# An eight-core attention and expert kernel: the sine of the rotation moves to GpSimd, two row operations move to ScalarE, and one weights load moves behind four key copies

## The chip, the cores and the metric

The kernel runs on the 8 cores of one Trainium2 chip. Each core computes 128 rows of the output (half of one of four sequences) and nothing is exchanged between cores. The metric is the device time in microseconds of the slowest core. Times inside an execution come from the hardware profiler, for one execution, counted from that core's first instruction.

## The reference, cut to what matters

Two layers, each an attention over a context and an expert feed-forward, all with residuals:

```python
x = x + L0_xattn(layernorm(x), ctx)          # keys and queries from ctx; x_m = xn @ softmax(q k^T)^T
x = x + L0_ffn(layernorm(x))                 # 8 experts, top 2, and a shared one
x = x + L1_xattn(layernorm(x), ctx, pos, pos)  # 32 heads of 8, axial rotation by cos/sin(pos * freq)
x = x + L1_ffn(layernorm(x))                 # 8 experts, top 2, and a shared one

# L0_xattn
query = ctx @ Wq.T + bq ; key = ctx @ Wk.T + bk
x_m = xn @ softmax(query @ key.T).T
# L1_xattn rotation
ang = pos[..., :, None] * freqs
out = stack([x1*cos(ang) - x2*sin(ang), x1*sin(ang) + x2*cos(ang)])
```

## The kernel before, in words

Everything is written by hand: each engine has one list of instructions, which it runs in the order of the code, and semaphores tie the lists together. `link` on VectorE or GpSimd makes an operation wait for the one before it on the same engine. `stirred(k, n)` puts n dummy matmuls on TensorE.

The stages in the order of time, with the names that the change touches:

- **Start.** SyncE issues nearly all loads from memory on one queue: `ctx_s` (context and first weights), `tok_s`, five slabs of the first feed-forward's weights `hid0_s`, `down0_s`, the second layer's weights `att_s`, `bout_s`, `w1_s`, `w2_s` (1280 KB each) and `b2_s`. ScalarE issues the small load of the rotation's angles (`ang_loaded`). `kz`, a block-sparse copy of the second attention's keys, is set to zero in two halves, one by VectorE and one by GpSimd (`KZ_CUT`).
- **First attention.** TensorE makes `Q0` and `K0` (L472, L473) from `ctx_s`. VectorE reduces the angles (L1080 to L1086), adds the query bias (`qT`, L1088), takes the statistics of x (L1090), adds the key bias (`kT`, L1092). TensorE makes the energies (L478), VectorE their maxima, ScalarE the exponentials (L830), and so on to `XM` (L490).
- **Rows of the second stage ("b").** VectorE adds `XM` to x (`xa`, L1115, with the sum of the row), makes minus the mean (`less_b`) and the normalised rows `xn["b"]` (L1119). TensorE transposes them (L453); ScalarE takes the high half of each value in fp16 (`turn_high`, L799), VectorE the low half, ScalarE the whole (`turn_rows`, L804).
- **First feed-forward.** Each slab of weights is split into a high fp16 part by ScalarE (L818 for the first slab in four pieces, L810 for the others) and a low one (L386, L391, mostly GpSimd). `hidden0(s)` (L520) multiplies slab s: high rows by high weights, high rows by low weights, low rows by high weights, for the gate and for the up part. Inside slab 0, between gate and up part, stands the router's product `gate0` (L458), which waits for `turn_rows`. `down0` (L548) follows.
- **Second attention.** GpSimd rotates the keys by `trig` (cos and sin, made by ScalarE at L824 from `ang`), TensorE transposes them (L561), ScalarE copies them to `kaT` (L875), and SyncE copies them within the core's memory to `kz` with 12 DMAs (L354), in three parts of four: groups 0 and 1, groups 2 and 3, groups 4 to 7. A part counts on `kz_ready[part]`. `natural(g)` (L626) multiplies the queries of group g by `kz`; group 0 waits for part 0, group 2 for part 1, group 4 for part 2. `max_turn`, `logits` (L652), `weights` (L926) and `values` (L668) follow in the order written.
- **Second feed-forward.** GpSimd splits `w1_s` and `w2_s` into high and low parts during the attention, TensorE multiplies, and one DMA stores the result.

Of the kernel before, what the change touches and what calls it, by code (L numbers as in the profile page):

```python
# [18 lines left out]
P = 128  # L19
# [22 lines left out]
PI_BELOW = 3.1415925  # L42
# [36 lines left out]
def xattn_moe_kernel(nc, ctx_in, tok_in, att_in, hid0_in, down0_in, w1_in, w2_in, b2_in, bout_in, out):  # L79
    with ExitStack() as ctx:  # L80
        def sb(name, *shape, dt=F32):
            return ctx.enter_context(nc.sbuf_tensor(name, list(shape), dt))
# [56 lines left out]
        ang, turns, trig = (sb(n, P, 3 * HD) for n in ("ang", "turns", "trig"))  # L139
# [7 lines left out]
        kz_words, KZ_CUT = kz[:].rearrange("p j g s -> p (j g s)").bitcast(F32), HG * G * S // 4  # L147
# [47 lines left out]
        ang_ready, trig_ready = sem("ang_ready"), sem("trig_ready")  # L195
# [127 lines left out]
        def _(sp):  # L323
# [20 lines left out]
            sp.dma_start(w2_s[:], w2_in.rearrange("(k p) n -> p k n", p=P)).then_inc(w2_loaded, 16)  # L344
# [15 lines left out]
        def _(pool):  # L360
# [13 lines left out]
            g.memset(kz_words[:, KZ_CUT:], 0.0).then_inc(kz_set, 1)  # L374
            pool.wait_ge(ang_ready, 1)
# [4 lines left out]
            g.memset(va[:, :, :, HD:HD + 1], 1.0).then_inc(slots_set, 1)  # L380

# [59 lines left out]
        def _(pe):  # L441
# [32 lines left out]
            stirred(5, 2)  # L474
# [29 lines left out]
            def hidden0(s):  # L504
                if s >= 2:
                    pe.wait_ge(act0_ready, s - 1)

                kinds = ((xnT_h, hid0_h, hid0_high[s], xnT_high["b"]), (xnT_h, hid0_l, hid0_low[s], None),
                         (xnT_l, hid0_h, None, xnT_low["b"]))
# [283 lines left out]
        def _(sc):  # L793
# [37 lines left out]
            turn("a", range(DC))  # L831
            sc.wait_ge(slab_loaded[0], 16)
            first_high(0, 0)
            sc.wait_ge(attT_psum, 1)
            copy(attT[:, 0], ATT_T[0]).then_inc(attT_ready[0], 1)
# [149 lines left out]
        def _(dve):  # L985
# [93 lines left out]
            dve.wait_ge(ang_loaded, 16)  # L1079
            link(v.tensor_tensor(ang[:], pos, freq, ALU.mult))  # L1080
            link(v.tensor_tensor(ang[:], ang[:], phase, ALU.add))
            link(v.tensor_scalar(turns[:], ang[:], 1.0 / (TWO_PI_HI + TWO_PI_LO), ROUND, ALU.mult, ALU.add))
            link(v.tensor_scalar(turns[:], turns[:], -ROUND, None, ALU.add))
            for part in (TWO_PI_HI, TWO_PI_LO):
                link(v.scalar_tensor_tensor(ang[:], turns[:], -part, ang[:], ALU.mult, ALU.add))
            v.tensor_scalar(ang[:], ang[:], PI_BELOW, -PI_BELOW, ALU.min, ALU.max).then_inc(ang_ready, 1)  # L1086
# [4 lines left out]
            dve.wait_ge(qk0_psum, 2)  # L1091
            v.tensor_scalar(kT0[:], K0, bk, None, ALU.add).then_inc(k0_ready, 1)  # L1092
# [19 lines left out]
            link(v.tensor_scalar(narrow_b[:], rstd["a"][:], rstd["a"][:, 0:1], -0.5, ALU.mult, ALU.mult))  # L1112
            link(v.tensor_scalar(narrow_eps_b[:], narrow_b[:], EPS, None, ALU.mult))
# [4 lines left out]
            link(v.tensor_scalar(less_b[:], sum_b[:], -1.0 / D, None, ALU.mult))  # L1118
# [221 lines left out]
```

## Time and profile before

| | |
|---|---|
| median of 3 runs | 77.22 us (75.72, 77.22, 77.4) |
| the profiled execution | 75.2 us |
| its span on the slowest core (core 6) | 73.4 us (the cores: 72.7 to 73.4) |
| busy: TensorE, VectorE, ScalarE, GpSimd | 63.6, 49.6, 42.6, 47.7 us |
| chain that ended last, by engine | TensorE 63%, VectorE 15%, DMA 9%, ScalarE 4% |

The span runs from the first to the last instruction of a core; the 1.8 us between it and the execution's time lie outside the instructions. Busy time of TensorE holds dummy matmuls too, so the chain, which says what each step waited for, tells more than the busy times.

### The profile page before, as it was taken

To read this page: it belongs to the slowest core of one execution; us is meant where nothing else is said; L and a number is where in the kernel's file an instruction comes from. 1 tells how busy PE (TensorE), PEld (TensorE's weight loads), DVE (VectorE), ACT (ScalarE), POOL (GpSimd) and SP (SyncE) were. 2 spreads that over 40 slices of the span, in tenths; PEclk is the share of its full clock that TensorE was granted. 3 is DMA by queue.
4 is the path that set the end of the run, shared out by engine and by line. 5 is a ranking of instruction groups with operands and counts; after the bars stand their busy time and mean duration, and the time that the engine had idled before them with its cause. 6 is when DMAs were issued, how large, how long until landed. Compare 5 with 4: busy or idle time off the path is not lost.

```text
span 73.4 us, 1593 instructions; the slowest of 8 cores (72.7 to 73.4 us)
## 1 busy us (share of the span) xinstructions
PE 63.6 (87%) x548; PEld 41.8 (57%) x548; DVE 49.6 (68%) x164; ACT 42.6 (58%) x107; POOL 47.7 (65%) x65
## 2 busy tenths in 40 slices
PE   2983899399999999999898789999999888999950
PEld 1250445137766768988573246766666334996730
DVE  3649788988888955403783998777825178879720
ACT  3407689099979432522972368678973581697300
POOL 7607539999994999850307989999999700045700
PEclk9999999999999999999999999999999999999999
DMA  0799999999999997996542230000000000000002
GB/s 0 240 193 248 285 305 311 340 292 295 369 291 264 200 244 215 278 293 229 205 149 59 69 96 9 0 0 0 0 9 0 0 0 0 9 0 4 0 0 71
DMA packets 5706, 10.23 MB, mean 139 GB/s; under 512 B 601, under 2 KB 4290, under 8 KB 5698
## 3 DMA queue, kind: packets, MB, share of 16 engines
q1 hardware_dynamic: 5554, 10.09, 47.3%
q8 instruction: 4, 0.07, 0.3%
q10 hardware_dynamic: 144, 0.04, 0.2%
q14 instruction: 4, 0.03, 0.2%
HBM read 9.47 MB, written 0.13 MB: 131 GB/s over the span
## 4 chain that ended last, share of the span: by engine, by line
PE 63%; DVE 15%; DMA 9%; ACT 4%; issue 3%; SPq 2%; DVEq 0%
PE bank L520 12%; PE bank L548 8%; PE bank L668 6%; PE bank L652 6%; DMA tok_s<-in_tok 5%; PE bank L626 4%; DMA kz<-kaT 4%; PE bank L275 3%; PE bank L277 3%; PE bank L276 3%; SPq L354 2%; PE bank L680 2%; PE bank L535 2%; PE bank L690 2%; DVE xn_b L1119 1%
## 5 line engine op out<-in xcount | busy, mean ns | idle before, releaser
L447 PE MATMUL bank<-stir 128*128 128x512 f16 x35 | 10.7, 422 | 1.3 <-POOL stir L370 1.3
L926 ACT ACTIVATE hid_h<-bank 128x512 f32<-128x512 f32 x16 | 9.6, 604 | 2.4 <-PE bank L652 2.2
L413 POOL TENSOR_TENSOR w_l<-w_s,w_h 128x1280 f16<-128x1280 f32 x4 | 10.5, 2618 | 0.3
L391 POOL TENSOR_TENSOR hid_l<-hid_s,hid_h 128x768 f16<-128x768 f32 (+1 forms) x6 | 9.2, 1557 | 1.1 <-ACT hid_h L810 1.1
L1197 DVE TENSOR_REDUCE qa<-bank 128x4 f16<-128x1024 f32 x7 | 8.5, 1229 | 1.3 <-PE bank L626 1.3
L438 POOL TENSOR_TENSOR hid_l<-hid_l 128x128 f16<-128x128 f32 (+1 forms) x6 | 3.3, 561 | 8.1 <-ACT hid_l L966 6.8
L548 PE MATMUL bank<-down_s,act0T 128*128 128x256 f32 (+1 forms) x28 | 6.7, 379 | 0.0
L810 ACT CAST hid_h<-hid_s 128x768 f16<-128x768 f32 (+1 forms) x8 | 6.0, 783 | 0.0
L447 PEld LDWEIGHTS bank<-stir 128*128 128x128 f16 x35 | 3.5, 105 | 4.2 <-POOL stir L370 1.3
L652 PE MATMUL bank<-qmT,kz 128*128 128x128 f16 x60 | 5.2, 219 | 0.4 <-ACT qmT L920 0.3
L652 PEld LDWEIGHTS bank<-qmT,kz 128*128 128x128 f16 x60 | 4.0, 98 | 2.3 <-ACT qmT L920 1.0
L548 PEld LDWEIGHTS bank<-down_s,act0T 128*128 128x128 f32 (+1 forms) x28 | 5.0, 190 | 0.5
L668 PE MATMUL bank<-hid_h,va 128*32 128x128 f32 x128 | 5.2, 279 | 0.0
L386 POOL TENSOR_TENSOR hid_l<-hid_s,hid_h 128x384 f16<-128x384 f32 x4 | 3.6, 913 | 2.2 <-ACT hid_h L818 2.2
L860 ACT ACTIVATE half<-bank,half_factor 128x384 f32<-128x384 f32 (+1 forms) x5 | 2.8, 561 | 3.7 <-PE bank L520 3.7
L626 PE MATMUL bank<-kz,qT 128*128 128x512 f16 x16 | 4.6, 381 | 0.2 <-DMA kz<-kaT 0.2
L520 PE MATMUL bank<-hid_h,xnT_h_b 128*128 128x384 f16 (+1 forms) x20 | 4.6, 312 | 0.1
L520 PE MATMUL bank<-hid_h,xnT_l_b 128*128 128x384 f16 (+1 forms) x20 | 4.6, 313 | 0.0
L520 PE MATMUL bank<-hid_l,xnT_h_b 128*128 128x384 f16 (+1 forms) x20 | 4.6, 312 | 0.0
L1041 DVE SCALAR_TENSOR_TENSOR both<-half,bank 128x384 f32<-128x384 f32 (+1 forms) x5 | 2.6, 518 | 2.6 <-ACT half L860 2.6
L275 PE MATMUL bank<-xnT_h_c,w_h 128*128 128x128 f16 x20 | 3.6, 219 | 0.3 <-DVE xnT_l_c L1029 0.3
L408 POOL CAST w_h<-w_s 128x1280 f16<-128x1280 f32 x3 | 3.7, 1250 | 0.0
(234 smaller groups left out, 162.6 us busy)
## 6 DMA issues: line engine op xcount, KB each, us to landing
hid_s<-in_hid SPq DMA_DIRECT2D x4, 768.0 KB, 10.2
w_s<-in_w SPq DMA_DIRECT2D x2, 1280.0 KB, 18.2
down_s<-in_down SPq DMA_DIRECT2D x1, 896.0 KB, 17.5
down_s<-in_down SPq DMA_DIRECT2D x1, 768.0 KB, 16.1
att_s<-in_att SPq DMA_DIRECT2D x1, 517.0 KB, 11.6
hid_s<-in_hid SPq DMA_DIRECT2D x1, 448.0 KB, 14.7
ctx_s<-in_ctx SPq DMA_DIRECT2D x1, 257.0 KB, 3.5
att_s<-in_att SPq DMA_DIRECT2D x1, 256.0 KB, 11.3
```

The costliest lines, as they stand in the source:

```text
L275: nc.tensor.matmul(to, ah, bh, start=first, stop=False)
L391: g.tensor_tensor(hid0_l[:, part], hid0_s[:, part], hid0_h[:, part], ALU.subtract).then_inc(hid0_low[s], 1)
L413: g.tensor_tensor(rest_of, src, high, ALU.subtract).then_inc(low, 1)
L447: mm(bank[:, k, 0:512], stir[:, 0:P], stir[:], start=True, stop=True)
L520: last = mm(place, rows["b"][:, c * P:(c + 1) * P], part, start=(kind == 0 and c == 0), stop=(kind == len(kinds) - 1 and c == DC - 1))
L548: last = mm(Y0, act0T[0:m, c], down0_s[0:m, c], start=(c == 0), stop=(c == NC0 - 1))
L626: last = mm(natural_place(g)[:, 2 * k:2 * k + 2], qT1[:, g], kz[:, 2 * k:2 * k + 2, g], start=True, stop=True)
L652: last = mm(logits_place(i)[:, j, t], kz[0:deep, 2 * k + j, g, t * P:(t + 1) * P], rows, start=True, stop=True)
L668: last = mm(place[r, at:at + P], va[:, t, HG * g + j], wT[:, (2 * g + j // 2) % WRING, j % 2, t], start=(t == 0), stop=(t == KT - 1))
L810: copy(hid0_h[:, piece0(s, k)], hid0_s[:, piece0(s, k)]).then_inc(hid0_high[s], 1)
L926: act(wT[:, i % WRING].rearrange("p j t q -> p (j t q)"), logits_place(i).rearrange("p j t q -> p (j t q)"), ACT.Exp, scale=SCALE).then_in ...
L1197: v.tensor_reduce(qa[:, HG * g:HG * (g + 1), MAXROW], natural_place(g), X, ALU.max, negate=True).then_inc(nmax_ready, 1)
```

## The change

Three things change, and a few orders with them.

- **Sine.** VectorE no longer reduces the angles and ScalarE no longer calls Sin (nor loads its table). GpSimd does both on 128x24 values: 8 operations of reduction and 13 of a polynomial, 21 in all, each waiting for the one before it. To make room GpSimd no longer zeroes a part of `kz`; VectorE takes three quarters of it, ScalarE one quarter (two operations of 512 words).
- **Key bias and second stage's rows.** `kT` is now made by ScalarE (an Identity with bias), and so is `xn["b"]` (an Identity with scale and bias). `less_b` is multiplied by `rstd` in the same VectorE operation as before; the two operations `narrow_b`, `narrow_eps_b` stand behind it instead of ahead of `xa`.
- **Last second weights load.** The DMA of `w2_s` is issued behind the four key copies of part 0, and so ahead of those of parts 1 and 2.
- Orders: ScalarE's copy of `attT` goes ahead of the first weights piece, `turn_high("b")` ahead of both pieces of slab 1; TensorE issues one dummy matmul less ahead of the energies; from slab 1 on, `hidden0` multiplies the low weights last.

```diff
@@ sync
-            sp.dma_start(w2_s[:], w2_in.rearrange("(k p) n -> p k n", p=P)).then_inc(w2_loaded, 16)
...
                 for j in range(HG):
                     r = slice(SLOT * j, SLOT * (j + 1))
                     sp.dma_start(kz[r, j, gs], kaT[r, gs]).then_inc(kz_ready[part], 16)
+                if part == 0:
+                    sp.dma_start(w2_s[:], w2_in.rearrange("(k p) n -> p k n", p=P)).then_inc(w2_loaded, 16)
@@ gpsimd
-            g.memset(kz_words[:, KZ_CUT:], 0.0).then_inc(kz_set, 1)
-            pool.wait_ge(ang_ready, 1)
...
+            pool.wait_ge(ang_loaded, 16)
+            link(g.tensor_tensor(ang[:], pos, freq, ALU.mult))
+            link(g.tensor_tensor(ang[:], ang[:], phase, ALU.add))
+            link(g.tensor_scalar(turns[:], ang[:], 1.0 / (TWO_PI_HI + TWO_PI_LO), ROUND, ALU.mult, ALU.add))
+            link(g.tensor_scalar(turns[:], turns[:], 1.0, -ROUND, ALU.mult, ALU.add))
+            for part in (TWO_PI_HI, TWO_PI_LO):
+                link(g.tensor_scalar(square[:], turns[:], -part, 0.0, ALU.mult, ALU.add))
+                link(g.tensor_tensor(ang[:], ang[:], square[:], ALU.add))
+            link(g.tensor_tensor(square[:], ang[:], ang[:], ALU.mult))
+            link(g.tensor_scalar(series[:], square[:], SINE[-1], SINE[-2], ALU.mult, ALU.add))
+            for term in reversed(SINE[:-2]):
+                link(g.tensor_tensor(series[:], series[:], square[:], ALU.mult))
+                link(g.tensor_scalar(series[:], series[:], 1.0, term, ALU.mult, ALU.add))
+            g.tensor_tensor(trig[:], series[:], ang[:], ALU.mult).then_inc(trig_ready, 1)
@@ tensor
-            stirred(5, 2)
+            stirred(5, 1)
             pe.wait_ge(q0_ready, 1)
             pe.wait_ge(k0_ready, 1)
...
-                kinds = ((xnT_h, hid0_h, hid0_high[s], xnT_high["b"]), (xnT_h, hid0_l, hid0_low[s], None),
-                         (xnT_l, hid0_h, None, xnT_low["b"]))
+                kinds = [(xnT_h, hid0_h, hid0_high[s], xnT_high["b"]), (xnT_l, hid0_h, None, xnT_low["b"])]
+                kinds.insert(1 if s == 0 else 2, (xnT_h, hid0_l, hid0_low[s], None))
@@ scalar
-            act(spare[:, 1:2], spare[:, 0:1], ACT.Sin)
-            sc.wait_ge(ang_ready, 1)
-            act(trig[:], ang[:], ACT.Sin).then_inc(trig_ready, 1)
             act(spare[:, 2:3], spare[:, 0:1], ACT.Exp)
+            sc.wait_ge(stir_set, 1)
+            for lo in range(KZ_CUT, HG * G * S // 2, 512):
+                last = nc.scalar.mul(kz_words[:, lo:lo + 512], stir[:], 0.0)
+            last.then_inc(kz_set, 1)
+            sc.wait_ge(ctx_loaded, 16)
+            sc.wait_ge(qk0_psum, 2)
+            act(kT0[:], K0, ACT.Identity, bias=bk).then_inc(k0_ready, 1)
...
+            sc.wait_ge(less_b_ready, 1)
+            act(xn["b"][:], xa[:], ACT.Identity, scale=rstd["a"][:, 0:1], bias=less_b[:]).then_inc(xn_ready["b"], 1)
             first_high(1, 1)
+
+            turn_high("b")
             split0(1, 0)
-
-            turn_high("b")
             split0(1, 1)
             turn_rows("b")
@@ vector
-            dve.wait_ge(ang_loaded, 16)
-            link(v.tensor_tensor(ang[:], pos, freq, ALU.mult))
...
-            v.tensor_scalar(ang[:], ang[:], PI_BELOW, -PI_BELOW, ALU.min, ALU.max).then_inc(ang_ready, 1)
             dve.wait_ge(qk0_psum, 1)
             v.tensor_scalar(qT0[:], Q0, bq, None, ALU.add).then_inc(q0_ready, 1)
             dve.wait_ge(tok_loaded, 16)
             link(v.bn_stats(stats["a"][:], x))
-            dve.wait_ge(qk0_psum, 2)
-            v.tensor_scalar(kT0[:], K0, bk, None, ALU.add).then_inc(k0_ready, 1)
...
-            link(v.tensor_scalar(less_b[:], sum_b[:], -1.0 / D, None, ALU.mult))
-            v.tensor_scalar(xn["b"][:], xa[:], less_b[:, 0:1], rstd["a"][:, 0:1], ALU.add, ALU.mult).then_inc(xn_ready["b"], 1)
+            v.tensor_scalar(less_b[:], sum_b[:], -1.0 / D, rstd["a"][:, 0:1], ALU.mult, ALU.mult).then_inc(less_b_ready, 1)
```

ScalarE, from the start of the first attention to the first pieces of slab 2, before (`hid_h<-hid_s 128x384` is a piece of slab 0, `128x768` one of a later slab; names in brackets are the semaphores waited for):

```order
L827 CAST ident<-tok_s 128x128 [waits tok_loaded]
L830 ACTIVATE att,sum<-bank,nmax 128x256 [waits nmax0_ready] x2
L815 COPY xnT_a<-bank 128x128 [waits xnT_psum_a] x2
L818 CAST hid_h<-hid_s 128x384 [waits slab_loaded0]
L835 COPY attT<-bank 128x256 [waits attT_psum]
L818 CAST hid_h<-hid_s 128x384 x3
L810 CAST hid_h<-hid_s 128x768 [waits slab_loaded1]
L799 CAST xnT_h_b<-bank 128x128 [waits xnT_psum_b] x2
L810 CAST hid_h<-hid_s 128x768
L804 COPY xnT_b<-bank 128x128 [waits xnT_low_b] x2
```

The same place in the changed kernel:

```order
L845 ACTIVATE kT<-bank,ctx_s 128x256 [waits qk0_psum,ctx_loaded]
L847 CAST ident<-tok_s 128x128 [waits tok_loaded]
L850 ACTIVATE att,sum<-bank,nmax 128x256 [waits nmax0_ready] x2
L831 COPY xnT_a<-bank 128x128 [waits xnT_psum_a] x2
L853 COPY attT<-bank 128x256 [waits attT_psum]
L834 CAST hid_h<-hid_s 128x384 [waits slab_loaded0]
L834 CAST hid_h<-hid_s 128x384 x2
L859 ACTIVATE xn_b<-xa,less_b,rstd_a 128x256 [waits less_b_ready]
L834 CAST hid_h<-hid_s 128x384
L815 CAST xnT_h_b<-bank 128x128 [waits xnT_psum_b] x2
L826 CAST hid_h<-hid_s 128x768 [waits slab_loaded1]
L826 CAST hid_h<-hid_s 128x768
```

`kT` and `xn_b` are new on ScalarE, and both pieces of slab 1 now stand between `turn_high` and `turn_rows`, where one stood.

SyncE's queue, its last loads and the key copies, before:

```order
L343 DMA w_s<-in_w 128x2x1280
L344 DMA w_s<-in_w 128x10x256
L345 DMA b_s<-in_b 9x256
L354 DMA kz<-kaT 32x512 [waits kaT_ready,kz_set,slots_set]
L354 DMA kz<-kaT 32x512 x3
L354 DMA kz<-kaT 32x512 [waits kaT_ready]
L354 DMA kz<-kaT 32x512 x3
L354 DMA kz<-kaT 32x1024 [waits kaT_ready]
```

The same in the changed kernel:

```order
L344 DMA w_s<-in_w 128x2x1280
L345 DMA b_s<-in_b 9x256
L354 DMA kz<-kaT 32x512 [waits kaT_ready,kz_set,slots_set]
L354 DMA kz<-kaT 32x512 x3
L356 DMA w_s<-in_w 128x10x256
L354 DMA kz<-kaT 32x512 [waits kaT_ready]
L354 DMA kz<-kaT 32x512 x3
L354 DMA kz<-kaT 32x1024 [waits kaT_ready]
```

The 1280 KB load `w_s<-in_w 128x10x256` now stands between the key copies of part 0 and those of part 1.

## Rows read from the trace of the kernel before

**Rows 1.** The page: the chain that ended last, by engine.

```profile
PE 63%; DVE 15%; DMA 9%; ACT 4%; issue 3%; SPq 2%; DVEq 0%
```

**Rows 2.** The chain in order of time, first attention (start us, us, what).

```profile
4.43 0.20 DVE ang L1080
...
6.66 0.49 DVE kT L1092
...
7.29 0.69 PE bank L478 x2
```

**Rows 3.** The timeline there (start us, us, engine line operation out<-in).

```profile
5.09 0.59 PE L473 MATMUL bank<-ctx_s 128*128 128x256 f32 x2
...
8.53 0.47 ACT L830 ACTIVATE att<-bank,nmax 128x256 f32<-128x256 f32 x1 [0.66 <-DVE nmax L1101]
```

**Rows 4.** The chain, second stage's rows to the router's product.

```profile
12.19 0.22 DVE narrow_b L1112
...
12.62 0.50 DVE xa L1115 x2
...
13.34 1.00 DVE xn_b L1119
...
16.30 0.61 PE bank L458 x4
```

**Rows 5.** The timeline there: TensorE's `XM`, ScalarE, slab 2's first product.

```profile
11.18 1.10 PE L490 MATMUL bank<-attT,xnT_a 128*128 128x256 f32 x4
...
14.75 0.43 ACT L799 CAST xnT_h_b<-bank 128x128 f16<-128x128 f32 x2 [1.75 <-PE bank L453]
...
15.07 0.85 ACT L810 CAST hid_h<-hid_s 128x768 f16<-128x768 f32 x1
...
15.80 0.45 ACT L804 COPY xnT_b<-bank 128x128 f32<-128x128 f32 x2
...
21.75 0.49 PE L520 MATMUL bank<-hid_h,xnT_h_b 128*128 128x384 f16 x2
```

**Rows 6.** GpSimd's groups by shape (xcount, busy us, mean ns, idle before).

```profile
L391 POOL TENSOR_TENSOR hid_l<-hid_s,hid_h 128x768 f16<-128x768 f32 x5 | 8.1, 1656 | 0.2 <-ACT hid_h L810 0.2
L386 POOL TENSOR_TENSOR hid_l<-hid_s,hid_h 128x384 f16<-128x384 f32 x4 | 3.6, 913 | 2.2 <-ACT hid_h L818 2.2
...
L417 POOL TENSOR_TENSOR gate_h<-tok_s,zero 128x16 f16<-128x16 f32 x1 | 0.2, 214 | 0.0
```

**Rows 7.** The chain, key copies to the second attention.

```profile
37.05 2.67 DMA kz<-kaT
...
39.85 0.60 PE bank L626 x2
...
43.07 0.40 PE bank L652 x4
```

**Rows 8.** The timeline: SyncE's issues, ScalarE's query copy, group 2's product.

```profile
19.45 2.53 SPq L344 DMA_DIRECT2D w_s<-in_w  x1
...
35.16 7.55 SPq L354 DMA_DIRECT2D kz<-kaT  x12
...
39.22 0.37 ACT L913 COPY qT<-bank 128x256 f16<-128x256 f16 x1 [0.77 <-PE bank L606]
...
42.22 0.59 PE L626 MATMUL bank<-kz,qT 128*128 128x512 f16 x2
```

**Rows 9.** Loads of `w_s` (two), then the key copies (twelve): issue to landing.

```profile
DMA to landing us min/median/max: 16.8/18.2/19.6
```

```profile
DMA to landing us min/median/max: 1.9/2.1/2.7
```

**Rows 10.** The chain on core 7.

```profile
35.85 3.22 DMA kz<-kaT
```

**Rows 11.** Windows: length, busy (x) of PE, PEld, DVE, ACT, POOL, clock, DMA, GB/s.

```profile
18.00:20.00 2.00, 2.00 (x12) 1.53 (x11) 1.74 (x12) 1.96 (x5) 2.00 (x2) 1.00 1.04 359
...
22.00:24.00 2.00, 2.00 (x15) 1.33 (x14) 1.75 (x5) 2.00 (x5) 1.02 (x2) 1.00 0.98 264
```

More of the change, by code:

```diff
@@ L41 @@
 ROUND = 12582912.0
-PI_BELOW = 3.1415925
+SINE = (0.9999999945096758, -0.166666645823956, 0.008333310398718903, -0.00019840155583442413,
+        2.752945823667613e-06, -2.46770033782151e-08, 1.3451587066448667e-10)
 GUESS = float(0x5f3759df - (1 << 30) - (1 << 22))
@@ L137, in xattn_moe_kernel @@
         act0T = sb("act0T", P, NC0, P)
-        ang, turns, trig = (sb(n, P, 3 * HD) for n in ("ang", "turns", "trig"))
+        ang, turns, square, series, trig = (sb(n, P, 3 * HD) for n in ("ang", "turns", "square", "series", "trig"))
         k_s = sb("k_s", P, KT, D)
@@ L146, in xattn_moe_kernel @@
         qT1, qmT, qmT_half = sb("qT1", P, G, P, dt=F16), sb("qmT", P, G, P, dt=F16), sb("qmT_half", HG // 2 * SLOT, P, dt=F16)
-        kz_words, KZ_CUT = kz[:].rearrange("p j g s -> p (j g s)").bitcast(F32), HG * G * S // 4
+        kz_words, KZ_CUT = kz[:].rearrange("p j g s -> p (j g s)").bitcast(F32), 3 * HG * G * S // 8
         WRING = 4
@@ L193, in xattn_moe_kernel @@
                              "xb_ready"))
-        ang_ready, trig_ready = sem("ang_ready"), sem("trig_ready")
+        trig_ready, less_b_ready = sem("trig_ready"), sem("less_b_ready")
         sum_q_ready, square_q_ready = sem("sum_q_ready"), sem("square_q_ready")
@@ L831, in _ @@
             turn("a", range(DC))
+            sc.wait_ge(attT_psum, 1)
+            copy(attT[:, 0], ATT_T[0]).then_inc(attT_ready[0], 1)
             sc.wait_ge(slab_loaded[0], 16)
             first_high(0, 0)
-            sc.wait_ge(attT_psum, 1)
-            copy(attT[:, 0], ATT_T[0]).then_inc(attT_ready[0], 1)
             first_high(0, 1)
             first_high(1, 0)
+            sc.wait_ge(less_b_ready, 1)
+            act(xn["b"][:], xa[:], ACT.Identity, scale=rstd["a"][:, 0:1], bias=less_b[:]).then_inc(xn_ready["b"], 1)
             first_high(1, 1)
+            turn_high("b")
             split0(1, 0)
-            turn_high("b")
             split0(1, 1)
@@ L1078, in _ @@
             v.memset(kz_words[:, 0:KZ_CUT], 0.0).then_inc(kz_set, 1)
-            dve.wait_ge(ang_loaded, 16)
-            link(v.tensor_tensor(ang[:], pos, freq, ALU.mult))
[L1081 to L1085, printed above, removed]
-            v.tensor_scalar(ang[:], ang[:], PI_BELOW, -PI_BELOW, ALU.min, ALU.max).then_inc(ang_ready, 1)
             dve.wait_ge(qk0_psum, 1)
@@ L1111, in _ @@
                 apart_step("a", rstd["a"])
+            dve.wait_ge(xm_psum, 1)
+            link(v.scalar_tensor_tensor(xa[:], XM, rstd["a"][:, 0:1], x, ALU.mult, ALU.add, accum_out=sum_b[:]))
+            v.tensor_scalar(less_b[:], sum_b[:], -1.0 / D, rstd["a"][:, 0:1], ALU.mult, ALU.mult).then_inc(less_b_ready, 1)
             link(v.tensor_scalar(narrow_b[:], rstd["a"][:], rstd["a"][:, 0:1], -0.5, ALU.mult, ALU.mult))
             link(v.tensor_scalar(narrow_eps_b[:], narrow_b[:], EPS, None, ALU.mult))
-            dve.wait_ge(xm_psum, 1)
-            link(v.scalar_tensor_tensor(xa[:], XM, rstd["a"][:, 0:1], x, ALU.mult, ALU.add, accum_out=sum_b[:]))
-            link(v.tensor_scalar(less_b[:], sum_b[:], -1.0 / D, None, ALU.mult))
-            v.tensor_scalar(xn["b"][:], xa[:], less_b[:, 0:1], rstd["a"][:, 0:1], ALU.add, ALU.mult).then_inc(xn_ready["b"], 1)
             moments("b", xa[:])
```

## The prediction

> **What bounds the kernel now.** I read the page first: a span of 73.4 us in an execution of 75.2 us (the table above), and a chain that is 63% TensorE, 15% VectorE and 9% DMA [rows 1]. TensorE from 16.3 us on is nearly back to back, so a change gains only what it takes off the stretches in which TensorE waits. Then the chain in order of time, which names three: VectorE's list before the energies, angles first, then query bias, statistics, key bias [rows 2]; the second stage's rows on VectorE [rows 4]; and the key copies, whose last one, issued at 37.05, lands 2.67 us later and lets `natural(0)` begin at 39.85 [rows 7]. The change touches all three. Last I read the timeline of the engines that are handed the work.
>
> **The start, step by step.** K0 is finished at 5.68 (5.09 + 0.59) [rows 3], but VectorE reaches the key bias only at 6.66 and ends it at 7.15; the energies start at 7.29, 0.14 later [rows 2]. In the changed kernel VectorE has zeroed its part of `kz` long before and takes the query bias as soon as Q0 is there, and ScalarE takes K0 at 5.72. The nearest row for its cost is the exponential of the same 128x256 shape from the same memory with a bias per row, 0.47 us [rows 3]; I take 0.45. That is 6.17, and the energies start at about 6.32. **Gain 0.97 us.** Both ScalarE pieces of `kz` lie in the time in which it waits for K0 anyway, since one table load goes.
>
> The Trainium skill (ScalarE: Activation LUTs, "What ACT_TABLE_LOAD costs") gives 280 ns plus 0.833 ns a column for an operation with a bias per row, an estimate of 0.49 us here; the gain would be 0.93 by it.
>
> **The second stage's rows.** All shifts by 0.97 up to `XM` (11.18 + 1.10 = 12.28 [rows 5], now 11.31). VectorE began `xa` at 12.62, because two `narrow` operations stood ahead from 12.19 [rows 4]; they now stand behind, where the wait for TensorE's transposes covers them (without that cover, 0.43 us). `xa` starts at 11.36, which is 1.26 early. From `xa` to the start of `xn_b` it was 0.72 (13.34 - 12.62); the same here, plus 0.05 to cross engines, is 12.13. On VectorE `xn_b` took 1.00 us [rows 4]. On ScalarE I take 0.47 again [rows 3], so 12.60: TensorE's transposes start **1.74 us early**.
>
> **What is late next.** This is not kept. TensorE's list meets `gate0` (L458) within slab 0, which waits for `turn_rows`. On ScalarE `turn_high` started at 14.75, one piece of slab 1 stood between at a pitch of 0.73 (15.07 to 15.80), and `turn_rows` started at 15.80 [rows 5]. Now `turn_high` starts at about 13.01 but two pieces stand between: 13.01 + 0.32 + 2 x 0.73 = 14.79 against 15.80. So `gate0`, at 16.30 before [rows 4], comes at 15.3, and **1.0 us** is what goes into the long back to back stretch. The later ScalarE work is shifted by the same 1.0.
>
> **The sine on GpSimd.** Its memsets end by about 4 us, the angles land at 4.43 [rows 2], and 21 dependent operations follow. The nearest row is a 128x16 operation of 0.21 us [rows 6]; 24 columns give some 0.22, and with 0.08 to pass from one to the next 0.30, or 6.3 us: done at 10.7. Bounds: 0.2 (the operation without a hand-over) and 0.45, that is 8.6 and 13.9. GpSimd began the first low weights at 10.46 before and has then four pieces of 0.91 and five of 1.66 [rows 6]. Counting from 10.7 with the pieces overlapping a little (0.88 and 1.61 from start to start), slab 2 is ready at 20.7 (slab 1 has more room). TensorE began slab 2 at 21.75 [rows 5], now 20.75, and with the low weights last it wants them two pairs of products later, at about 21.4. So the sine costs nothing, with 0.7 us to spare.
>
> The Trainium skill (GPSIMD Engine Reference, "Elementwise - side-by-side cycle accounting") measures an elementwise operation as 1.96 times slower on GpSimd; a rule against this change, taken up below.
>
> **The key copies.** SyncE issues them at 0.63 us (7.55 for twelve, 35.16 on) [rows 8]. The `w2` load, issued at 19.45, took 19.6 us, the longer of the two loads, to land, 39.05, while copies land in as little as 1.9 us [rows 8, 9]; the last of part 0 took 2.67, and on core 7, where it was issued earlier, at 35.85, it took 3.22 [rows 10]. So a copy stands behind what the same queue was given earlier. With `w2` left ahead, the copies would land at 39.7 however early they were issued, and the 1.0 us would be lost here. With `w2` out of the way they land at 36.05 + 2.0 = 38.05, and the other input decides: the query copy ended at 39.59 (39.22 + 0.37) [rows 8], now 38.6. `natural(0)` starts at 38.66: **1.19 us early**.
>
> **What `w2` costs in its new place.** It is issued at 37.68 - 1.0 = 36.68, and then come part 1's copies. By the same reading they stand behind its 1.31 MB. Moved at 359 GB/s or at 264 GB/s [rows 11] that is 3.65 or 5.0 us, and 1.9 us pass from an issue to a landing [rows 9], so `w2` is done between 42.2 and 43.6, and part 1 some 0.3 later. All cores load then, but with nothing else in their queues, so I take the fast end: part 1 at 42.9. `natural(2)` was at 42.22 [rows 8] and could now be at 41.03. TensorE waits nearly 2 us: it starts at 43.04, takes 0.43, and the next `logits` comes at 43.47, where it was at 43.07 [rows 7]. From there TensorE is back to back again and nothing is given back. **Net +0.4 us** (0.0 to +1.5); the 1.2 us gained are spent here. Part 2 is issued by 43 and wanted two groups later: it fits. GpSimd needs `w2` only after `w1`, some 7 us after this place.
>
> The Trainium skill (DMA: Bandwidth & Descriptors, "Queues, rings and completion order") says that each DMA engine consumes descriptors in ring order, and that a semaphore's increment lands only behind all that engine's earlier writes; that is the rule against this place of `w2`, and the late copies of core 7 agree with it.
>
> **Sum.** Start -0.97, second stage -0.77, `turn_rows` +0.74, key copies' part 0 -0.19, part 1 behind `w2` +1.59: +0.4 us, or 75.6 us against the profiled 75.2. The runs shown have 75.72 as their lowest and 77.22 as their median, 0.5 and 2.0 above the profiled one. I add 0.5 and forecast **76.1 us**.
>
> **Rivals.**
> 1. *Part 1 is not held by `w2`*: the copies slip in between, or `w2` is quicker than its bytes say. For it: copies of part 0 mostly landed within 2.7 us with `w2` on its way [rows 9]. Against it: core 7 [rows 10]. Then the 1.19 stay: 74.0 by the profile, 74.5 as forecast. 0.2; a further 0.5 somewhere would make it faster than 2%.
> 2. *`w2` holds more.* Slower than before, by one wait: at 264 GB/s, and with an issue as long as in the trace, 2.53 us instead of some 0.75 [rows 8], part 1 lands at 43.9 and part 2 after 46. `logits` comes at 44.5 and group 4 late again: +1.6, 77.3 as forecast. It decides from a landing of part 1 past 44. 0.18.
> 3. *The sine is too slow.* At 0.44 for each operation it ends at 13.7, slab 2's low parts come at 23.7 where 21.4 is wanted, and the gain of 1.0 turns to a loss of 1.3 at the end of the feed-forward; as the copies are then later too, `w2` loses as much again as forecast: +2.7 in all, 78.4. It decides from 0.33 an operation. 0.07. The skill's rule above (1.96 times the 0.20 us that VectorE took for the same operation [rows 2]) is close to this case.
> 4. *ScalarE does not take its new work in time*, and the change doesn't do what it says: `turn_rows` keeps its old time. Then every time of the key copies is 1.0 later than forecast, `logits` too: +1.4, 77.1. 0.05.
>
> The forecast itself has 0.5.
>
> **Range and chances.** From rival 1 to the dear end of rival 2, with the spread of the median between 0.5 and 2.0 above the profile: 74.3 to 77.7. What a measurement can tell from no change is about 2%, 1.5 us. Faster by more: half of rival 1 and a little of the rest, 0.12. Slower by more: rival 2, rival 3, less their mild ends, 0.2. The rest, 0.68, is within it.
>
> **What would show it.** Energies near 6.3; the transposes of `xn_b` near 12.6; `gate0` near 15.3 with a wait for `xnT_b`; `trig` done near 10.7; no wait of TensorE for low weights; `natural(0)` near 38.7; then TensorE idle for nearly 2 us ahead of group 2, released by a `kz` copy. Wrong would be: no wait there, a wait for `hid_l` in slabs 1 or 2, or a granted clock below 1.00, which is what all rows shown have [rows 11], behind the wait.

## The result, and the profile after

The changed kernel takes **82.84 us** (median of 4 runs, 82.36 to 83.2) where the kernel before takes 76.47 (median of 4, 75.33 to 77.4): **1.089 of the time before, 95% interval 1.079 to 1.099**. The forecast was 76.1, its range ended at 77.7. The medians here and below are over all executions; the ratios leave out those in which one die was slowed, so a ratio need not be the quotient of two medians, and on the chip of four of the runs below (long rows, dummies in the wait, the control, the first run of rows ahead) they leave one execution of the kernel before out of thirteen, so those ratios are weak.

The profiled execution took 82.36 us, its slowest core, core 3, 80.6 us. First the view by core (span, mean granted clock):

```profile
core 3: 80.6 us, clock 0.958
...
core 6: 77.0 us, clock 0.956
core 7: 79.7 us, clock 0.957
```

All eight lost (77.0 to 80.6 us; 72.7 to 73.4 before), and all have a mean clock of 0.956 to 0.958, where it was 0.998 to 1.000 before. What ended last, by engine, answers to [rows 1]:

```profile
PE 71%; issue 8%; ACT 7%; DVE 6%; DMA 5%; DVEq 0%; ACTq 0%
```

The new entry is "issue". The chain of core 3 in order of time (start us, us, what) says where it is, and answers to [rows 2, 4, 7]:

```profile
4.63 1.22 PE bank L488 x2
...
6.81 0.48 ACT kT L845
...
7.43 2.05 PE bank L494 x4
...
13.46 0.50 DVE xa L1125 x2
...
14.24 0.60 ACT xn_b L859
...
17.54 0.50 PE bank L474 x3
...
40.88 0.62 PE bank L642 x2
...
43.43 4.93 issue
48.36 1.01 PE bank L642 x2
```

`natural(2)` (L642, the second place), wanted at 43.43, starts at 48.36. TensorE stands for 4.93 us, and two products of the same shape as those that took 0.62 at 40.88 then take 1.01. "Issue" means that the profile names nothing that the engine waited for. But the last copy of part 1, for which the code has `natural(2)` wait, was issued at 42.65 and landed 5.61 us later, at 48.27, just ahead of 48.36. Core 6, the quickest, has the same stretches:

```profile
6.00 0.68 PE bank L494 x2
...
11.90 0.60 ACT xn_b L859
...
14.81 0.34 ACT xnT_b L820 x2
...
15.20 0.61 PE bank L474 x4
...
38.54 0.62 PE bank L642 x2
...
41.09 3.39 issue
44.48 1.01 PE bank L642 x2
```

What SyncE did at that place on core 3 (timeline of its queue: start, us, what), and what its engines saw (columns as in [rows 11]); both answer to [rows 8, 11]:

```profile
36.40 2.43 SPq L354 DMA_DIRECT2D kz<-kaT  x4
38.87 0.57 SPq L356 DMA_DIRECT2D w_s<-in_w  x1
39.49 6.22 SPq L354 DMA_DIRECT2D kz<-kaT  x8
```

```profile
40.00:41.00 1.00, 0.97 (x7) 0.35 (x6) 0.22 (x1) 0.37 (x1) 0.92 (x4) 1.00 0.00 0
...
42.00:43.00 1.00, 0.59 (x6) 0.35 (x7) 1.00 (x3) 0.44 (x2) 0.92 (x4) 1.00 1.01 306
...
45.00:46.00 1.00, 0.00 (x0) 0.00 (x0) 0.00 (x0) 0.00 (x0) 1.00 (x1) 0.50 1.08 381
...
47.00:48.00 1.00, 0.00 (x0) 0.00 (x0) 0.00 (x0) 0.00 (x0) 1.00 (x2) 0.50 0.43 96
...
49.00:52.00 3.00, 3.00 (x25) 2.17 (x27) 1.94 (x3) 1.12 (x3) 3.00 (x2) 0.56 0.02 5
52.00:55.00 3.00, 3.00 (x54) 2.03 (x52) 2.36 (x3) 2.21 (x7) 2.92 (x2) 1.00 0.00 0
```

The DMA engines move nothing at first, then 267 to 381 GB/s from 42 to 47 us; VectorE and ScalarE are as idle as TensorE; and the granted clock falls to 0.50 (1.2 GHz) while TensorE stands, and is back at 1.00 (2.4 GHz) only by 52 us, though TensorE has been busy since 48.4. From issue to landing on core 3, `w2` first, then the twelve copies; before, [rows 9] had the copies at 1.9 to 2.7:

```profile
DMA to landing us min/median/max: 8.5/8.5/8.5
```

```profile
DMA to landing us min/median/max: 1.8/4.1/7.5
```

The stages side by side (us of each core's own start):

| | before, core 6 | forecast | after, core 6 | after, core 3 |
|---|---|---|---|---|
| energies | 7.29 | 6.32 | 6.00 | 7.43 |
| `gate0` | 16.30 | 15.3 | 15.20 | 17.54 |
| `natural(0)` | 39.85 | 38.66 | 38.54 | 40.88 |
| `natural(2)` | 42.22 | 43.04 | 44.48 | 48.36 |
| end | 73.4 | 73.8 | 77.0 | 80.6 |

On core 6 the forecast holds within 0.3 us up to `natural(0)`. The loss comes behind it.

### The profile page after: what moved, and what is told of

It reads as the page before. It is cut to its first block, busy times and chain, and to the rows that moved or that the text cites. A ratio compares the mean times of both kernels' runs of the same rounds, so it can differ in the third digit from the quotient of the medians.

```text
span 80.6 us, 1603 instructions; the slowest of 8 cores (77.0 to 80.6 us)
## 1 busy us (share of the span) xinstructions
PE 67.1 (83%) x547; PEld 43.8 (54%) x547; DVE 48.7 (60%) x155; ACT 42.9 (53%) x108; POOL 51.2 (64%) x85
## 2 busy tenths in 40 slices
DMA packets 5705, 10.22 MB, mean 127 GB/s; under 512 B 601, under 2 KB 4290, under 8 KB 5698
## 4 chain that ended last, share of the span: by engine, by line
PE 71%; issue 8%; ACT 7%; DVE 6%; DMA 5%; DVEq 0%; ACTq 0%
PE bank L536 10%; PE bank L564 8%; PE bank L684 6%; PE bank L642 6%; PE bank L668 6%; DMA ctx_s<-in_ctx 5%; PE bank L463 4%; PE bank L276 3%; PE bank L494 3%; PE bank L278 2%; PE bank L277 2%; PE bank L612 2%; PE bank L696 2%; PE bank L551 2%; ACT hid_h L826 2%
## 5 line engine op out<-in xcount | busy, mean ns | idle before, releaser
L463 PE MATMUL bank<-stir 128*128 128x512 f16 x34 | 11.3, 446 | 1.3 <-POOL stir L372 1.3
L407 POOL TENSOR_TENSOR hid_l<-hid_s,hid_h 128x768 f16<-128x768 f32 (+1 forms) x6 | 9.7, 1656 | 0.3 <-ACT hid_h L826 0.3
L642 PE MATMUL bank<-kz,qT 128*128 128x512 f16 x16 | 5.5, 443 | 5.0 <-issue 4.9
L668 PE MATMUL bank<-qmT,kz 128*128 128x128 f16 x60 | 5.7, 233 | 0.1
L668 PEld LDWEIGHTS bank<-qmT,kz 128*128 128x128 f16 x60 | 4.6, 106 | 2.0 <-issue 0.8
L942 ACT COPY qmT<-bank 128x128 f16<-128x128 f16 x8 | 2.1, 261 | 5.9 <-PE bank L654 5.9
L642 PEld LDWEIGHTS bank<-kz,qT 128*128 128x128 f16 x16 | 1.2, 105 | 6.6 <-issue 5.8
```

Source lines behind the costliest of these rows:

```text
L407: g.tensor_tensor(hid0_l[:, part], hid0_s[:, part], hid0_h[:, part], ALU.subtract).then_inc(hid0_low[s], 1)
L463: mm(bank[:, k, 0:512], stir[:, 0:P], stir[:], start=True, stop=True)
L642: last = mm(natural_place(g)[:, 2 * k:2 * k + 2], qT1[:, g], kz[:, 2 * k:2 * k + 2, g], start=True, stop=True)
L668: last = mm(logits_place(i)[:, j, t], kz[0:deep, 2 * k + j, g, t * P:(t + 1) * P], rows, start=True, stop=True)
```

## The experiments

**`w2` alone, both ways.** First the changed kernel with only the `w2` load back where it stood, ahead of `b2` and of all copies.

```diff
+            sp.dma_start(w2_s[:], w2_in.rearrange("(k p) n -> p k n", p=P)).then_inc(w2_loaded, 16)
             sp.dma_start(b2_s[:], b2_in).then_inc(b2_loaded, 16)
...
-                if part == 0:
-                    sp.dma_start(w2_s[:], w2_in.rearrange("(k p) n -> p k n", p=P)).then_inc(w2_loaded, 16)
```

> The changed kernel with the load of w2_s back where it was, ahead of b2_s; all else as changed. Theory (queue order: part 1 of the key copies stands behind w2_s in SyncE's queue, and TensorE's clock falls while it waits): no long wait ahead of group 2, granted clock 1.00 from about 10 us on, part 0 lands near 39 as before, so span 72.9 to 73.9, time 75 to 76. Rival (the sine, ScalarE's new work or the cold start of the clock make the loss): still 79 or more.

Measured: 78.01 us against 76.21 before it on the same chip, ratio 1.009 (1.002 to 1.015). The loss of 9% is gone, and nothing is seen of the 1 us that the rest was to gain. The chain of core 3 shows one reason:

```profile
36.80 3.50 DMA kz<-kaT
...
40.43 0.60 PE bank L641 x2
```

A copy of part 0 takes 3.50 us behind `w2`, and `natural(0)` is at 40.43. The other cores differ: this copy took 1.9 to 5.4 us, and on three of the eight `natural(0)` did not wait for it. This is the step of the prediction by which the copies do not land earlier, however early they are issued, while `w2` is ahead.

Then the kernel before, with only `w2` moved to where the change puts it.

```diff
-            sp.dma_start(w2_s[:], w2_in.rearrange("(k p) n -> p k n", p=P)).then_inc(w2_loaded, 16)
             sp.dma_start(b2_s[:], b2_in).then_inc(b2_loaded, 16)
...
+                if part == 0:
+                    sp.dma_start(w2_s[:], w2_in.rearrange("(k p) n -> p k n", p=P)).then_inc(w2_loaded, 16)
```

> The kernel before with nothing changed but the place of the w2_s load, behind the four copies of part 0. Theory (queue order): w2_s is issued near 37.7 and lands 7 to 9 us later, part 1 some 0.8 behind; TensorE waits 3.5 to 5 us ahead of group 2 and its clock falls to half for about 7 us; span 78 to 81. Rival (it takes the earlier start of the changed kernel to do harm, because w1_s or the other core of a pair is still loading): under 76.

Measured: 82.83 us, ratio 1.088 (1.079 to 1.096). This one line makes the whole loss; neither the sine nor the key bias nor the second stage's rows is needed for it. The chain of its core 6:

```profile
41.83 6.07 issue
47.90 1.01 PE bank L627 x2
```

**`w2` behind all copies.** The changed kernel, with the load behind the twelfth copy.

```diff
-                if part == 0:
-                    sp.dma_start(w2_s[:], w2_in.rearrange("(k p) n -> p k n", p=P)).then_inc(w2_loaded, 16)
+            sp.dma_start(w2_s[:], w2_in.rearrange("(k p) n -> p k n", p=P)).then_inc(w2_loaded, 16)
             sp.wait_ge(y_ready, 1)
```

> The changed kernel with w2_s issued behind all twelve key copies. Theory (queue order): part 1 lands 1.9 to 2.1 us after its issue, no wait ahead of group 2, clock stays at 1.00; w2_s is issued near 42 and lands near 50, where GpSimd begins with it at about 50 and has 6 us of room; span 72.2 to 73.0, time 74 to 75, the gain of 1.0 that was forecast for the first stages. Rival (w2_s slows whatever runs beside it, or GpSimd's splits come too late): over 75.

Measured: 76.04 us, ratio 0.999 (0.994 to 1.003). The wait ahead of `natural(2)` and the low clock are gone on all cores, so it is the copies behind `w2` that made them. The view by core:

```profile
core 3: 74.6 us, clock 1.000
...
core 6: 72.0 us, clock 1.000
```

The quickest core, core 6, ends 5 us earlier than in the changed kernel (77.0); on the slowest, core 3, the start was late, as in the changed kernel. Core 7 (73.8) had another wait, taken up below.

**Is it the order within SyncE's queue?** The prediction had said that a copy stands behind what the same queue was given earlier. So `w2` went to ScalarE's queue, behind the last piece of `kaT`.

```diff
-                if part == 0:
-                    sp.dma_start(w2_s[:], w2_in.rearrange("(k p) n -> p k n", p=P)).then_inc(w2_loaded, 16)
...
             take_keys(2)
+            sc.dma_start(w2_s[:], w2_in.rearrange("(k p) n -> p k n", p=P)).then_inc(w2_loaded, 16)
```

> The changed kernel with w2_s issued at about the same time, behind the third copy to kaT, but from ScalarE's queue instead of SyncE's. Theory (order within one queue): the key copies pass w2_s; part 1 lands within 3 us of its issue, the wait ahead of group 2 is under 1 us, span 72.5 to 74. Rival (the 16 DMA engines or the memory are busy with w2_s, whatever queue it is in): part 1 lands at 43 to 47 as in the changed kernel, the clock falls, span 77 to 80.

Measured: 82.65 us, ratio 1.086 (1.069 to 1.102). The copies have SyncE's queue to themselves and are held all the same, now part 0 too, on the chain of core 6:

```profile
36.87 7.55 DMA kz<-kaT
44.42 0.14 issue
44.56 1.87 PE bank L640 x4
```

The view of the DMA queues from 41 to 42 us on that core (packets, MB, share of 16 engines; q10 is ScalarE's queue with `w2`, q1 SyncE's with the copies):

```profile
q10 hardware_dynamic: 318, 0.33, 99.1%
q1 hardware_dynamic: 15, 0.01, 2.7%
```

So it does not take the order within SyncE's queue to hold the copies; whether that order adds to it where both stand in one queue, this run cannot say. The Trainium skill (DMA: Bandwidth & Descriptors, "Issuing engines are not separate DMA queues") says that DMAs of all issuing engines run on the same 16 engines; the trace agrees, as the two shares above add up to the whole of these engines' time.

The copies do pass, but one at a time. The same view from 40.0 to 41.5 us, then from 41.5 to 42.3:

```profile
q10 hardware_dynamic: 428, 0.44, 95.5%
q1 hardware_dynamic: 48, 0.03, 6.7%
```

```profile
q10 hardware_dynamic: 287, 0.29, 103.1%
```

The 48 packets are one copy (32 rows and 16 small writes). It was issued at 35.60, ahead of `w2` (35.63), and landed only at 41.79; then none passes against 287 rows of `w2`, though seven more copies had been issued by 41.5. The same page ("Queues, rings and completion order") says that each engine takes turns between the queues for which it has work, a packet of descriptors at a time. The trace fits such turns if a turn of `w2` is long and one of the copies short: by count of the packets some 450 to 550 of its 1280 rows run ahead of the second copy and some 600 to 700 more ahead of the third, on all eight cores. What sets the length of a turn is open; no run varied it.

**Is it `w2`'s many short rows?** The changed kernel, with the host's layout of `w2` such that each partition has one row of 10 KB.

```diff
-                    sp.dma_start(w2_s[:], w2_in.rearrange("(k p) n -> p k n", p=P)).then_inc(w2_loaded, 16)
+                    sp.dma_start(w2_s[:].rearrange("p k n -> p (k n)"), w2_in).then_inc(w2_loaded, 16)
```

> The changed kernel with w2 laid out in memory so that each of the 128 partitions reads one row of 10 KB, where it read ten rows of 1 KB; same bytes, same place in the queue. Theory A (what holds part 1 is the number of rows that have to be set up and moved, 1280 of them): w2_s lands some 5 us after its issue instead of 7 to 9, the later cores of each pair do not start 3 us late, part 1 lands near 42, time 77 to 79. Theory B (bytes alone): landing and time stay as in the changed kernel, 82 to 83.

Measured: 82.21 us, ratio 1.057 (1.042 to 1.072), against a kernel before that took 77.36 on that chip. Core 6 has 4553 DMA packets, where core 3 of the changed kernel has 5705, and still:

```profile
46.74 1.01 PE L642 MATMUL bank<-kz,qT 128*128 128x512 f16 x2 [4.74 <-issue]
```

`w2` took 8.4 us to land there. Over the eight cores TensorE waits 3.0 to 4.8 us, 4.0 in the mean, where the changed kernel has 3.4 to 5.6 and 4.4: the form of the rows is a small part of the wait at most.

**Is it `w2`'s bytes?** The first half of `w2` stays where the change put the load, the second goes behind all copies.

```diff
                 if part == 0:
-                    sp.dma_start(w2_s[:], w2_in.rearrange("(k p) n -> p k n", p=P)).then_inc(w2_loaded, 16)
+                    sp.dma_start(w2_s[:, :NC1 // 2], w2_in[:NC1 // 2 * P].rearrange("(k p) n -> p k n", p=P)).then_inc(w2_loaded, 16)
+            sp.dma_start(w2_s[:, NC1 // 2:], w2_in[NC1 // 2 * P:].rearrange("(k p) n -> p k n", p=P)).then_inc(w2_rest, 16)
             sp.wait_ge(y_ready, 1)
```

> The changed kernel with w2 in two halves: the first half stays where the change put it, behind the four copies of part 0, the second half goes behind all twelve copies. If the copies of part 1 are held because the DMA engines work w2's bytes off first, half the bytes are worth about half the hold: the changed kernel took 7 to 9 us from w2's issue to its landing, of which about 2 are start-up, so the first half lands 4.5 to 6 us behind its issue, part 1 about 1 us after it (near 42 on the quick cores, 44 to 45 on the others), natural(2) starts 2 to 3 us earlier than 44.5 to 48.4, and the time is 79 to 80.5 us. If the hold is a fixed one (any bulk transfer in that place delays the copies alike), natural(2) stays at 44.5 to 48 and the time at 82 to 83 us.

Measured: 79.38 us, ratio 1.048 (1.037 to 1.060). The idle time of TensorE ahead of `natural(2)` is 1.03 to 2.84 us, 1.90 in the mean of eight cores, where the changed kernel has 3.38 to 5.55, 4.44 in the mean. Half the bytes, a little under half the wait. Core 5, the slowest, in its chain:

```profile
41.77 2.80 issue
```

and the landing of the half on core 6, against 7.0 us for the whole there:

```profile
DMA to landing us min/median/max: 5.3/5.3/5.3
```

**What does the clock cost?** The changed kernel with 20 dummy matmuls of TensorE in the wait, ahead of group 2.

```diff
+                if g == 2:
+                    pe.wait_ge(nmax_ready, 2)
+                    stirred(0, 20)
```

> The changed kernel with 20 dummy matmuls on TensorE in the long wait ahead of group 2 (4.3 us at full clock). Theory (part of the loss is the clock, which falls to half in that wait and stays there for 6.8 us): the granted clock stays at 1.00, the wait ends as late as before on the slowest cores, and the time falls by 1.0 to 1.3 us, to 81.2 to 81.8. Rival (the wait is all of the loss and the half clock hides behind other engines): no change within 0.3 us, or slower because the dummies end after the copies on the quicker cores.

Measured: 82.69 us over 5 executions (81.19 to 84.89), without a ratio. The profile answers the question. Core 3 in windows, and its timeline:

```profile
44.00:46.00 2.00, 2.00 (x11) 0.78 (x8) 0.00 (x0) 0.00 (x0) 2.00 (x2) 1.00 0.41 101
```

```profile
46.28 0.60 PE L645 MATMUL bank<-kz,qT 128*128 128x512 f16 x2
```

The clock stays at 1.00, the two products take 0.60, and from `natural(2)` to the end of core 3 it is 77.3 - 46.28 = 31.0 us, as before (73.4 - 42.22 = 31.2 on core 6); in the changed kernel it is 80.6 - 48.36 = 32.2. So the half clock costs **1.2 us** on this core. On all eight this stretch is 31.0 to 31.2 us with dummies and 32.1 to 32.8 in the changed kernel, 1.4 more in the mean; the wait is the rest of the loss. The median did not follow: `natural(2)` came no earlier, at 46.3 to 48.4 on the eight cores, on core 6 because the dummies themselves lasted until 46.65, 1.1 us past the landing of part 1.

**What a late `w2` does.** As a control, the kernel before with `w2` behind all its copies.

```diff
-            sp.dma_start(w2_s[:], w2_in.rearrange("(k p) n -> p k n", p=P)).then_inc(w2_loaded, 16)
...
+            sp.dma_start(w2_s[:], w2_in.rearrange("(k p) n -> p k n", p=P)).then_inc(w2_loaded, 16)
             sp.wait_ge(y_ready, 1)
```

> The kernel before with w2_s issued behind all twelve key copies: the control for the version of the changed kernel with the same place of w2_s, whose ratio to the kernel before was 0.999. If the sine, the key bias and the second stage's rows gain the 1.0 us that was forecast, this one is slower than that version by that, 1.01 to 1.02 against the kernel before. If they gain nothing on the slowest core, both are alike, 1.00.

Measured: 79.8 us, ratio 1.034 (1.018 to 1.051), where the changed kernel with `w2` in this place had 0.999 on another chip. By the expectation this is slower because it lacks the rest of the change; but 1.034 is more than the 1.01 to 1.02 expected, and a stop on single cores is part of it. What the rest gains stays open. On core 4, the slowest (77.4), TensorE stops amid a row of equal products, on nothing that the trace names:

```profile
51.07 0.33 PE L652 MATMUL bank<-qmT,kz 128*128 128x128 f16 x3
53.65 0.22 PE L652 MATMUL bank<-qmT,kz 128*128 128x128 f16 x1 [2.25 <-issue]
```

Two more things are late there. GpSimd waits for `w_s`, and the DMA view of 50.5 to 52.5 us has a load of instructions (q8), which in the other cores of this run came by 48.1:

```profile
POOL w_h L408 <- DMA w_s<-in_w: 2.5, 1, 2.5
```

```profile
q8 instruction: 1, 0.02, 3.1%
```

**Rows ahead of the second piece of slab 1.** The prediction had `turn_rows` behind two pieces of slab 1. Here, with `w2` behind all copies, ScalarE does `turn_rows` after the first.

```diff
             split0(1, 0)
-            split0(1, 1)
             turn_rows("b")
+            split0(1, 1)
```

> The changed kernel with w2_s behind all key copies, and turn_rows of the second stage ahead of the second piece of slab 1 on ScalarE. Theory (the router's product waits for ScalarE's two pieces): gate0 comes 0.7 us earlier, at 14.4 to 15.2 on the quicker cores, and the time is 0.5 to 0.7 us under that version's 76.04, 75.3 to 75.6. Rival (slab 1's high weights or GpSimd's low ones are late then, or the slowest core is set by something else): no change.

Measured: 77.57 us against 77.36 before it on that chip, ratio 0.989 (0.981 to 0.998). Since the interval nearly reaches 1, the same kernel ran again on another chip:

> The kernel of e8 again, unchanged, beside the kernel before and the two that build on it, on another chip. e8 gave 0.989 of the kernel before with an interval of 0.981 to 0.998. If the gain is real, it comes out again at 0.98 to 0.995; if it was the chip of that job, the ratio is 0.995 to 1.005, as in e3.

Measured: 76.13 us against 76.39, ratio 0.997 (0.992 to 1.003). `gate0` does come without a wait (at 15.13 on core 2 of the first of the two runs, energies at 6.67 there; 8.46 later, where core 6 of the changed kernel has 9.20), but a gain in time over `w2` behind all copies is not established.

**Seven dummies at the start.** This was to cover the late context on cores like core 3.

```diff
             pe.wait_ge(stir_set, 1)
-            stirred(5, 6)
+            stirred(5, 7)
```

> The kernel of e8 (w2 behind all copies, rows ahead of the second piece of slab 1) with seven dummy matmuls instead of six ahead of Q0. Theory: on cores 0 and 3 the context lands late and TensorE stands idle for a while ahead of Q0 or K0, after which it runs at half clock until 10 us instead of 4.3 to 6.5 us, so Q0, K0 and the energies cost about 1 us more there; a seventh dummy (0.42 us at half clock) covers that gap, the energies of these cores start by 6.5 to 6.8 and the slowest core ends 0.3 to 1 us earlier than in e8; the quick cores lose at most 0.4 us. Rival: the moment of the full clock does not hang on that gap; the late cores stay at half clock until 10 us, the energies start no earlier, and the time is that of e8 or up to 0.4 us more.

Measured: 77.83 us, ratio 1.002 (0.996 to 1.008), where its parent has 0.997 on the same chip. Neither profile had a core with so late a start, so the theory was not put to the test; the dummy brought nothing. This run's profile has the stop again, on cores 2 (2.28 us) and 4 (1.43). The chain of core 2, and the clock behind the stop:

```profile
49.82 2.28 issue
```

```profile
52.00:56.00 4.00, 3.90 (x49) 2.68 (x49) 0.24 (x1) 2.51 (x6) 3.92 (x3) 0.61 0.02 4
```

**Half of `w2` back.** The kernel of `turn_rows` ahead, with the first half of `w2` ahead of all copies, as before the change, and the second half behind them all.

```diff
+            sp.dma_start(w2_s[:, :NC1 // 2], w2_in[:NC1 // 2 * P].rearrange("(k p) n -> p k n", p=P)).then_inc(w2_loaded, 16)
             sp.dma_start(b2_s[:], b2_in).then_inc(b2_loaded, 16)
...
-            sp.dma_start(w2_s[:], w2_in.rearrange("(k p) n -> p k n", p=P)).then_inc(w2_loaded, 16)
+            sp.dma_start(w2_s[:, NC1 // 2:], w2_in[NC1 // 2 * P:].rearrange("(k p) n -> p k n", p=P)).then_inc(w2_rest, 16)
             sp.wait_ge(y_ready, 1)
```

> The kernel of e8 with the first half of w2 back ahead of all copies, where it stood before the change, and the second half behind all copies. By bytes: the copies of part 0 wait behind half as much as with all of w2 in front, so natural(0) is at 38 to 39 on most cores as in e8, and what arrives late behind the copies (GpSimd's loads of w_s, TensorE's instruction load) comes about 2 us earlier than in e8, so the stalls of about 1.3 us near 50 us on single cores are gone: the slowest core is 0.5 to 1 us quicker than in e8, 75 to 75.5 us where the kernel before has 76.3. If part 0 is held as much by half of w2 as by all of it, the time is that of the kernel with w2 back in its place: 1.01 of the kernel before.

Measured: **75.45 us against 76.39 before, ratio 0.990 (0.981 to 0.999)**; the changed kernel has 1.089. Seven cores end at 72.4 to 72.9 and one at 73.6. The interval nearly reaches 1, as that of `turn_rows` ahead did on its first chip and not on its second, and this kernel ran on one chip alone: a gain of 1% is likely, not established. Copies land about as in [rows 9], `natural(0)` waits for none, and half of `w2` behind them takes 5.4 us (core 3):

```profile
DMA to landing us min/median/max: 1.8/1.9/3.0
```

```profile
38.96 0.62 PE bank L643 x2
```

No core has a stop of over 0.45 us between 45 and 58 us. In the five runs with the whole of `w2` behind all copies, 7 of 40 core profiles have one of 1.0 us or more. On six of these seven a load of 16 KB of instructions starts only at 48.7 us or later, on most other cores between 42 and 47; in the run with half of `w2` back it starts at 47.6 at the latest. The trace does not say whose instructions they are; I take them for TensorE's, which has by far the most. On all seven the stop ends 2.1 to 2.5 us after this load starts, also on the one where it starts at 45.4 and on two where the trace names VectorE's maxima (`qa`) as what ended the stop; on six it also ends 0.1 to 0.4 us after `w2` lands, though nothing that TensorE does there needs `w2`. That this load, late behind `w2`, makes the stop is therefore likely, but no run isolated it, and a late load need not cost as much: a core with the load at 49.7 stopped for only 0.45 us.

## Why the prediction was wrong

**The step that failed is "What `w2` costs in its new place"**, and with it the sentence behind it, that "from there TensorE is back to back again". The place and the wait were forecast, with a small net loss; the size was not. On core 6:

- Issue at 36.68: it was 36.57. Landing between 42.2 and 43.6: it was 43.58, at the dear end, not at the fast end that I took because other queues were empty (which by my own terms is 42.5 for part 1 and not 42.9). Part 1 "some 0.3 later" was 0.8 later, 44.39, so `natural(2)` came at 44.48 instead of 43.04: **1.44 us**.
- I costed no clock, though I had named a clock below 1.00 as what would prove me wrong. From `natural(2)` to the end the forecast had 73.8 - 43.04 = 30.8 us; it was 32.5. Of the difference **1.3 to 1.5** is the clock (32.5 against the 31.2 of before and the 31.0 with dummies). The rest, 0.2 to 0.4, is that I let the next `logits` follow after 0.43, where the two products of `natural(2)` alone take 0.59 [rows 8].
- Against the forecast's 73.8 that makes 73.8 + 1.4 + 1.7 = 76.9; core 6 has 77.0.

**The slowest core was not core 6.** Core 3 ends 3.6 us later: 2.3 from the start (`gate0` at 17.54 against 15.20), and 1.5 from the longer wait behind `w2`, less 0.3 that it gains behind `natural(2)`. On core 3 `w2` took 8.5 us from issue to landing where core 6 had 7.0. The forecast carried one core's stage times through and read the landing from transfers in quiet surroundings; the core that issued later got less.

**The reason given for the hold was not the whole of it.** "So a copy stands behind what the same queue was given earlier" was read from two rows. On a queue of its own `w2` holds the copies as long, so being in the same queue is not what it takes. The rule of ring order, which I had set beside it, speaks of one ring; it fits the changed kernel, where part 1 landed at about the time of `w2` (on core 6 at 43.10 to 44.39, `w2` at 43.58), but it cannot explain the run with two queues. That the copies would be held was right, for a reason that was right at most in part. What the runs show in its place is that the same 16 engines serve both, and that the hold shrinks with the bytes of the load.

The other steps:

- *Start*, -0.97 for energies at 6.32. ScalarE's key bias took 0.48 (forecast 0.45). Energies at 6.00 on core 6, at 7.43 on core 3, where the context landed only at 0.74 + 3.85 = 4.59 and TensorE did the same products more slowly (Q0 1.22 us in its chain, 0.77 in core 6's). Right in size on quick cores, lost on the slowest.
- *Second stage's rows.* `xn_b` on ScalarE took 0.60, not 0.47, and the transposes stood at 12.5 on core 6 (forecast 12.6).
- *What is late next.* `gate0` waited 0.73 us for `xnT_b` behind two pieces of slab 1 and started at 15.20 (forecast 15.3). Right.
- *The sine.* Pitch 0.31 us (forecast 0.30). Most of the operations took 0.21 to 0.23 us, some 1.1 times VectorE's 0.20 for the same 24 columns. The 1.96 times that the prediction took from the Trainium skill (GPSIMD Engine Reference, "Elementwise - side-by-side cycle accounting"), measured there on 2048 columns, does not hold for so few. On core 6 the last operation starts at 10.56 and the first low weights at 10.75 follow at once. No wait of TensorE for low weights is in the list of its waits. Rival 3 did not come.
- *Key copies' part 0.* `natural(0)` at 38.54 (forecast 38.66). Right, and the run with `w2` back showed the reverse: behind `w2` the same copies take 3.5 us.
- *Rival 2*, "`w2` holds more", named the right mechanism, and put its price at +1.6 and its point of decision at a landing of part 1 past 44. Part 1 landed at 44.39 to 48.27, and the loss was over 6 us: its bound, 264 GB/s plus a longer issue, had neither the clock nor the spread between cores. *Rival 1* (not held) and *rival 4* (ScalarE late) did not come.
- The gain without `w2`'s move, some 1 us by the sum, is seen on core 6 with `w2` behind all copies (72.0 against 73.4) and not in the ratio (0.999). The kernel with half of `w2` on either side of the copies has 0.990, which is not established.

## What to carry to other kernels

A bulk load that is moved out of the way of one small transfer stands in the way of the next: it must go where nothing small and urgent is issued for as long as it lasts, and another queue was no way out here. If there is no such place, it can be cut in two, each half in a gap of its own, which cost nothing here. When a change puts a wait of microseconds ahead of TensorE, add what the clock loses behind it, here a further 1.1 to 1.8 us. Take the landing time of the slowest core, not of the one whose chain was read.

## What the runs showed of the hardware

- **The clock.** TensorE's granted clock fell from 1.00 to 0.50 in the waits of all eight cores (3.4 to 5.6 us), and on core 3 it was back only by 52 us, although TensorE was back to back from 48.4 us on. With dummy matmuls in the wait it stayed at 1.00 there.
- **A core and its neighbour.** Of cores 0 and 1, 2 and 3, 4 and 5, 6 and 7, the one that issues `w2` later waits longer for its first bytes in the changed kernel: core 6 issued it at 36.57 and moves 206 GB/s from 38 us on; core 7 issued it at 37.52 and moves nothing from 39 to 40. Core 6 in the first fence, core 7 in the second:

```profile
38.00:39.00 1.00, 0.97 (x7) 0.24 (x5) 0.00 (x0) 0.37 (x1) 0.86 (x5) 1.00 0.92 206
```

```profile
39.00:40.00 1.00, 0.97 (x7) 0.24 (x5) 0.00 (x0) 0.37 (x1) 0.86 (x5) 1.00 0.00 0
```

  Landing took 9.2 us on core 7 and 7.0 on core 6. No run isolated it.
- **A late bulk load may hold a load of instructions**: the stops of 1.0 to 2.3 us near 50 us, which end 2.1 to 2.5 us after the start of a 16-KB load of instructions that on six of seven cores comes only at 48.7 us or later. That the one makes the other is likely, not shown.
- **A bulk load and small copies on two queues.** The copies of 32 KB passed one at a time, each after several hundred rows of `w2`, and took up to 7.7 us to land where they took 1.9 to 2.7 without such a load beside them.
- **The pace at the start.** Energies took 2.05 us for four instructions on core 3 and 0.68 for two on core 6 (0.51 and 0.34 each), while the profile gives a granted clock of 1.00 for both; why it differs from core to core is open.
